# A two-layer cross-attention kernel: a new deal of maximum tiles, small items, VectorE's share and products of ones over 128 steps

**Profile.** The page is one execution under the profiler, slowest core; times in us unless marked ns, Lnnn a source line. Parts: engine busy times, 40 slices in busy tenths (PEclk is TensorE's granted clock), DMA queues, the critical chain, the costliest instruction groups (busy, mean ns, idle before and its releaser), DMA issues.

```text
span 261.7 us, 6823 instructions; the slowest of 8 cores (258.3 to 261.7 us)
## 1 busy us (share of the span) xinstructions
PE 236.5 (90%) x2088; PEld 143.4 (55%) x2088; DVE 202.5 (77%) x386; ACT 166.7 (64%) x213; POOL 80.6 (31%) x83
## 2 busy tenths in 40 slices
PE   5699998899999999979879989979999999999884
PEld 5565675565555555646655555645645445555442
DVE  4577879678779899899777899899879889886033
ACT  2553339676777676488546757578767577568970
POOL 8290596585229970142201000052141000100100
PEclk9999999999999999999988999999999999999999
DMA  5795069400664800000202000000022001010001
GB/s 129 243 240 103 1 147 245 96 13 11 194 132 105 186 19 5 2 14 5 71 23 63 23 4 20 4 12 9 12 84 71 4 12 24 3 54 22 21 24 40
DMA packets 11193, 16.28 MB, mean 62 GB/s; under 512 B 4296, under 2 KB 7688, under 8 KB 11160
## 3 DMA queue, kind: packets, MB, share of 16 engines
q1 hardware_dynamic: 10092, 13.15, 20.2%
q0 software_dynamic: 624, 1.64, 2.0%
q10 hardware_dynamic: 444, 1.06, 1.2%
HBM read 4.79 MB, written 0.52 MB: 20 GB/s over the span
## 4 chain that ended last, share of the span: by engine, by line
PE 66%; issue 9%; DMA 9%; DVE 9%; ACT 4%; POOL 1%; DVEq 1%; ACTq 0%; POOLq 0%; SPq 0%
PE ring L696 21%; PE po L825 20%; PE ps L802 10%; DVE negmax L1073 6%; PE ps L637 4%; DMA late<-w_qkv 4%; DMA q_stack<-q_split_next 3%; PE ring L657 3%; PE ring L645 3%; ACT probs L1004 2%; DMA q_stack<-q_split 1%; PE ps L728 1%; PE ring L673 1%; PE ring L704 1%; DVE nm_parts L1054 1%
## 5 line engine op out<-in xcount | busy, mean ns | idle before, releaser
L1073 DVE TENSOR_REDUCE negmax<-ring 128x1 f32<-128x512 f32 x256 | 162.3, 683 | 22.5 <-PE ring L696 20.9
L1004 ACT ACTIVATE probs<-ps 128x1024 f32<-128x1024 f32 x128 | 128.3, 1024 | 47.9 <-PE ps L802 47.1
L696 PE MATMUL ring<-k_stack,q_stack 64*128 64x512 f32 x256 | 94.9, 466 | 9.7 <-DVE negmax L1073 4.6
L802 PE MATMUL ps<-q_stack,k_stack 64*128 64x256 f32 x512 | 81.6, 307 | 2.5 <-ACT probs L1004 1.8
L696 PEld LDWEIGHTS ring<-k_stack,q_stack 64*128 64x128 f32 x256 | 41.9, 185 | 55.2 <-issue 53.2
L802 PEld LDWEIGHTS ps<-q_stack,k_stack 64*128 64x128 f32 x512 | 57.2, 186 | 9.9 <-issue 8.3
L825 PE MATMUL po<-probs,vx 128*32 128x256 f32 x768 | 55.6, 392 | 0.9 <-ACT o_raw L970 0.8
L825 PEld LDWEIGHTS po<-probs,vx 128*32 128x32 f32 x768 | 18.8, 109 | 17.4 <-issue 6.5
L1351 POOL TENSOR_TENSOR attn<-attn,dens 128x256 f32<-128x256 f32 x5 | 3.7, 731 | 64.4 <-DMA dens<-dinv 64.4
L825 PE MATMUL po<-probs,k_split 128*32 128x256 f32 x256 | 18.6, 388 | 0.0
L1285 POOL TENSOR_TENSOR rstd<-var,mhalf 128x2 f32<-128x2 f32 x4 | 2.9, 714 | 45.0 <-DVE var L1033 45.0
(11 more groups left out here) (129 smaller groups left out, 216.5 us busy)
## 6 DMA issues: line engine op xcount, KB each, us to landing
k_stack<-k_split SPq DMA_DIRECT2D x12, 256.0 KB, 4.1
k_stack<-k_split_next SPq DMA_DIRECT2D x9, 256.0 KB, 4.7
q_stack<-q_split SPq DMA_DIRECT2D x9, 128.0 KB, 2.4
attn<-o_raw SPq DMA_DIRECT2D x15, 64.0 KB, 2.0
q_stack<-q_split_next POOLq DMA_DIRECT2D x3, 256.0 KB, 6.8
q_stack<-q_split POOLq DMA_DIRECT2D x6, 128.0 KB, 2.4
dens<-dinv SPq DMA_DIRECT2D x20, 32.0 KB
probs<-ctxT SPq DMA_DIRECT2D x1, 512.0 KB, 6.2
```

The lines of the kernel that those rows point to most:

```text
L696: mm = nc.tensor.matmul(dst, q_stack[lane, 2 * g + j, at:at + P], k_stack[l][lane, 2 * g + j, BANK * kh:BANK * kh + BANK], start=True, sto ...
L802: mm = nc.tensor.matmul(ps[:, s % 2, i, HQ * j:HQ * j + HQ], k_stack[l][lane, 2 * g + j, P * kb:P * kb + P], q_stack[lane, 2 * g + j, HQ * ...
L1004: nc.scalar.activation(probs[:, s % PROBS, :], ps[:, s % 2].rearrange("p i n -> p (i n)"), ACT.Exp, scale=SCALE).then_inc(probs_ready, 1)
L1073: nc.vector.tensor_reduce(negmax[:, G % 2, kh, col:col + 1], src, AX.X, ALU.max, negate=True).then_inc(vector_emptied, 1)
```

**Starting point.**

| what | value |
|---|---|
| time, median of 3 runs | 263.59 us (263.06 to 265.01) |
| the profiled execution: its time, span of the slowest core | 263.48 us, 261.7 us (core 2) |
| spans of the 8 cores | 258.3 to 261.7 us |
| mean granted TensorE clock, cores 0 to 7 | 0.980, 0.987, 0.993, 0.992, 0.992, 0.987, 0.987, 1.000 |
| busy on core 2: TensorE, VectorE, ScalarE, GpSimd | 236.5, 202.5, 166.7, 80.6 us |
| chain of waits that ended last: TensorE, issue, DMA, VectorE, ScalarE | 66%, 9%, 9%, 9%, 4% of the span |

**Reference program.**

```python
# layer 0: x (512 x 256) attends to ctx (1024 x 256)
Q, K, V = x @ Wq.T + bq, ctx @ Wk.T + bk, ctx @ Wv.T + bv      # 16 heads of 16
attn = softmax(Q K^T / sqrt(16), axis=-1)
y = layernorm((attn @ V) @ W_o.T + b_o + x) * ln_gamma + ln_beta
# layer 1: y attends to ctx; the weights are cut to {-1, 0, 1} * gamma
bit_quant = lambda W: clip(round(W / (mean|W| + 1e-5)), -1, 1) * mean|W|
xn = layernorm(y) * gamma + beta
q, k, v = xn @ bit_quant(Wq).T + bq, ctx @ bit_quant(Wk).T + bk, ctx @ bit_quant(Wv).T + bv
out = y + softmax(q k^T * 16**-0.5) @ v @ bit_quant(Wo).T + bo
```

**Change tried.** Only tables of numbers change; no function does. The max tiles are dealt anew over the steps (234 tiles in the table before and after; by groups of 8 steps 14, 18, 16, 17, 15, 16, 16, 20, 13, 16, 12, 19, 18, 17, 5, 2 before and 15, 17, 17, 15, 16, 16, 16, 19, 13, 16, 14, 17, 19, 16, 7, 1 after). Small items move by one to five steps, and more steps put two items ahead of the products with the values. VectorE instead of ScalarE copies the transposed maxima of groups 2, 4, 9 and 15 and empties the bank ('v', 1, 0), so that it empties three of the four banks of layer two's values. The products of ones ahead of items become 18 in place of 12, and those at the start 10 in place of 8. (One more, in `BUSY_PLACED`, stays.)

```diff
-WARMING = 8
+WARMING = 10
-BETWEEN = (... (4, ('sk', 1, 0)), (7, ('sk', 1, 1)), ...)
+BETWEEN = (... (4, ('sk', 1, 1)), (7, ('sk', 1, 0)), ...)
-MAXT_LEAD = (3, 3, 3, 3, 3, 3, 5, 3, 4, 3, 3, 3, 3, 3, 3)
+MAXT_LEAD = (3, 3, 3, 3, 3, 3, 5, 3, 4, 4, 3, 3, 3, 3, 3)
-AHEAD = '22211240222112222221122222211222222112102121122221211222402112222221122222201422222112222221122222211222202112322221101223211222'
+AHEAD = '22211240222112222221122222211222222112102121122221211222402112222221102222201442222112222221122222211222202110322221101223221222'
-BEFORE_VALUES = '02022222240222200202222202022222040232220212221202022222020122220202222202022222000222220202222202022222020222120202222202012222'
+BEFORE_VALUES = '22122222241222202212222222122222241222222211222222120222221122212212222222122222201220222212222222122222221222222212222222112222'
-VALUES_TAKEN = '00020202020202020211111111111111110202020202020202020202020202020202020202021111112011111111111111111111111102020202020202020202'
+VALUES_TAKEN = '00020202020202020211102111111111111102020202020202020202020202020202020202022011112011111111111111111111111102020202020202020202'
-BUSY_BEFORE = {('xnT', 1): 1, ('q1', 1): 2, ('sq0',): 1, ('max', 0, 0, 0, 1, 0): 4, ('q0', 0): 2, ('xnT', 0): 1, ('sk', 0, 1): 1}
+BUSY_BEFORE = {('xnT', 1): 1, ('q1', 1): 3, ('max', 0, 0, 0, 1, 0): 4, ('q0', 0): 2, ('xnT', 0): 1, ('sk', 0, 1): 1, ('sq1',): 1, ('k', 1, 0, 0): 1, ('maxT', 8): 1, ('maxT', 0): 1, ('v', 0, 0): 2}
-TILES_OF = ("04031222402314222311223224031223",
-            "22230132201412241324131133130424",
-            "14021122104320242212004123240341",
-            "31402224023313230410000000020000")
+TILES_OF = ("04031223411322222213221413140132",
+            "24230122311302241324131133130423",
+            "14030032102430242222004223240231",
+            "32402224023213230330000100100000")
-GAM_STEP = 5
-K1_STEPS = (10, 12, 16, 20)
+GAM_STEP = 7
+K1_STEPS = (11, 12, 16, 20)
-QUANT_STEPS = (0, 9, 27, 27)
-BO_STEPS = (16, 83)
-RES_STEP = 11
-ADD_STEPS = (27, 30, 83, 90)
+QUANT_STEPS = (3, 14, 27, 30)
+BO_STEPS = (14, 85)
+RES_STEP = 13
+ADD_STEPS = (29, 31, 85, 87)
-COMPACT_SOON = (3, 4, 6)
-COMPACT_INVERT, COMPACT_SPREAD, COMPACT_DIVIDE = (5, 6, 13)
-INVERT_AFTER = {(0, 1): (3, 4, 5, 6), (1, 1): (4, 4, 5, 6), (3, 1): (-9, -4, -4, -4)}
-DIVIDE_AFTER = {(0, 1): (6, 7), (1, 1): (6, 7), (3, 1): (-3, -1)}
+COMPACT_SOON = (6, 3, 3)
+COMPACT_INVERT, COMPACT_SPREAD, COMPACT_DIVIDE = (5, 6, 16)
+INVERT_AFTER = {(0, 1): (4, 5, 5, 6), (1, 1): (4, 4, 5, 6), (3, 1): (-9, -5, -5, -4)}
+DIVIDE_AFTER = {(0, 1): (6, 7), (1, 1): (6, 6), (3, 1): (-4, -3)}
-TURN, SPLIT_X1, PROJECT_Q1, SPLIT_Q1, STACK_Q1 = (15, 16, 17, 18, 17)
+TURN, SPLIT_X1, PROJECT_Q1, SPLIT_Q1, STACK_Q1 = (15, 16, 17, 18, 18)
-AFTER_TILES = {('xnT', 0), ('o', 1, 1), ('k', 1, 0, 1), ('o', 2, 1), ('k', 1, 1, 0), ('xnT', 1), ('o', 2, 0), ('o', 0, 1), ('q1', 1), ('bo', 0)}
+AFTER_TILES = {('o', 0, 1), ('q1', 1), ('v', 0, 3), ('xnT', 1), ('k', 1, 0, 0), ('q1', 0), ('xnT', 0), ('o', 1, 1), ('o', 2, 1)}
-TO_VECTOR = {('v', 1, 1), ('v', 1, 3)}
+TO_VECTOR = {('v', 1, 1), ('maxT', 4), ('v', 1, 0), ('v', 1, 3), ('maxT', 2), ('maxT', 9), ('maxT', 15)}
```

More of the change, by code:

```diff
@@ L59 @@
 FIRST_TILES = 24
-BETWEEN = ((4, ('sq1',)), (4, ('sk', 1, 0)), (7, ('sk', 1, 1)), (8, ('k', 0, 1, 0)), (11, ('q0', 1)), (14, ('v', 0, 0)), (16, ('k', 0, 1, 1)), (17, ('maxT', 0)), (19, ('v', 0, 1)), (22, ('v', 0, 2)))
+BETWEEN = ((4, ('sq1',)), (4, ('sk', 1, 1)), (7, ('sk', 1, 0)), (8, ('k', 0, 1, 0)), (11, ('q0', 1)), (14, ('v', 0, 0)), (16, ('k', 0, 1, 1)), (17, ('maxT', 0)), (19, ('v', 0, 1)), (22, ('v', 0, 2)))
 V0_STEP = 5
-MAXT_LEAD = (3, 3, 3, 3, 3, 3, 5, 3, 4, 3, 3, 3, 3, 3, 3)
-AHEAD = '22211240222112222221122222211222222112102121122221211222402112222221122222201422222112222221122222211222202112322221101223211222'
+MAXT_LEAD = (3, 3, 3, 3, 3, 3, 5, 3, 4, 4, 3, 3, 3, 3, 3)
```

**Forecast.** The prediction took TensorE to bound the kernel where the change acts. Its terms, 2.2 + 0.4 - 3.3 - 0.6 = -1.3 us, gave 262.3 us, with a range of 259.0 to 266.2 us.

**Outcome.** New time over old: 1.0216, so slower.

The changed kernel takes 269.79 us (median; 267.68 to 270.75), the kernel before 263.3 us in the same comparison: a ratio of 1.0216, with a 95% interval of 1.0149 to 1.0283. It is slower; whether by more than 2% stays unclear. Ratios here are of mean times and leave out a few slow runs (up to 284.1 us). The profiled execution took 267.68 us, and its slowest core spanned 265.7 us (core 3).

What follows compares the result with a forecast made beforehand.

Steps and rivals of the forecast that it cites:

- TensorE bounds the kernel where the change acts: TensorE busy 30.03 of 32 us between 28 and 60 us; work added to its dense stretches is paid in full.
- The new deal gives back half of the 6.6 us that TensorE waits for VectorE, 3.3 us: TensorE's waits for VectorE's reductions (4.6 us) and split maxima (2.0 us): a more even deal saves 3.3 us.
- The moved normalisation and quantization steps count as nothing: Moved normalisation and quantization steps: counted as no change in time.
- The products bring 0.6 us of clock back: Stretch with granted clock 0.94: products keep TensorE active; full clock returns 1.8 us, a third counted for the slowest core.
- 2.2 us of the products are paid: Six added products of ones inside the run, 0.55 us each, 3.3 us together; 2.2 us put on the path.
- 0.4 us of VectorE's added work is paid: VectorE gains four copies and one bank, about 2.4 us in all; 0.4 us put on the path.
- The sentence for the slower side: All 3.3 us of products and 2.4 us of VectorE's work paid, half the gain kept: about 267.3 us; chance 0.22 (slower by over 1%).

**Why the prediction was wrong.**

The main cause of the 2.2% is the new order of the first 40 steps. With these steps put back, and the rest of the change kept, the kernel took 0.998 of the time before (0.9941 to 1.0019). The loss has two parts. On a core at full clock steps 8 to 40 took 57.0 us in place of 53.9 us, with TensorE's idle time up from 1.8 to 4.2 us, and the rest of the run was as long as before (152.7 us). And the clock fell more often on some core: the slowest core of a run rose by 5.1 us (262.3 to 267.4 us), 2.0 us more than the 3.1 us of the order itself.

**TensorE bounds the kernel where the change acts: right.** Idle time that the change added to TensorE between 52 and 110 us arrived at the end undiminished.

**The new deal gives back half of the 6.6 us that TensorE waits for VectorE, 3.3 us: this step failed, with the wrong sign.** On cores at full clock TensorE's waits for reductions and split maxima went from 6.3 to 7.0 us over the whole run. I read evenness from the sums over groups of eight steps. With only the deal of the first 40 steps and its orders of items and values changed, steps 8 to 40 took 57.2 us, against 54.0 us with these put back too, though they hold one tile fewer. The traces point to how many tiles meet within two or three steps: there are three banks, and in a run of tiles VectorE reduces one each 0.6 us. The new deal has 3, 4 and 1 tiles in steps 7 to 9 (2, 4 and 0 before) and four tiles in step 33 (two before). Step 8 grew from 0.92 to 1.61 us, and steps 33 and 34 together from 2.15 to 3.86 us. With the deal and its orders put back in the changed kernel, both returned to their old lengths, TensorE's idle time in steps 8 to 40 returned to 1.8 us, these steps took 54.6 us, and the time was 1.0056 of before. Crowding is shown for these single steps only: steps nearby with fewer tiles made up for part of it (steps 32 to 40 grew by 0.6 us), and the deal was not tried apart from the orders.

From step 40 on, where nothing was lost, the deal gave nothing back either. There TensorE's waits for split maxima fell from 2.0 to 0.8 us, but those for reductions rose from 3.8 to 4.5 us.

**The moved normalisation and quantization steps count as nothing: this step failed.** The quantization of the output weights, moved by three steps on GpSimd, met VectorE's split of one group's maxima (a tiny subtraction that takes their low parts). The split took 1.23 us in place of 0.16 us, on all eight cores over 1.2 us, and TensorE waited 1.19 us for it. With that one number put back the split took 0.16 us, steps 8 to 40 shrank by 1.0 us, and no core's clock fell near 91 us. The trace of before had shown the price: a split near 114 us took 0.97 us beside a GpSimd operation. With all small items of these steps put back, the time was 1.0082 of before, though steps 8 to 40 were still 57.2 us long: no core's clock fell near 54 or 91 us.

**The products bring 0.6 us of clock back: this step failed.** In the stretch from 130 to 160 us, where the prediction looked for it, one core of eight fell before (core 2) and one in the changed kernel (core 6). And other stretches lost: five of eight cores fell between 45 and 100 us, where no core of before began a fall. The falls near 91 us come behind a stretch in which TensorE stood waiting: in the eight profiled executions six of the 14 cores fell whose split was held up, and none of the 50 others. With the mean of the weights back at step 5 and layer two's first projection of keys back at step 10 (7 and 11 in the change), TensorE waited for the mean: three cores, which had already fallen near 42 us, fell again near 48 us behind a wait of 1.4 us; the other five had this wait too (1.1 to 1.3 us) and did not fall. The falls near 54 us have no such wait ahead of them: on a core that fell at 53.8 us the longest wait from 45 us on was 0.2 us. They came in kernels that have both the crowded step 8 and those two items at their late steps, and were absent when either was put back; what brings them about stays open. The Trainium skill (TensorE: Matmul & The Clock Gate, section "What's actually happening") states that a gate lowers TensorE's clock to half by how busy it has been; the records here agree, with granted clocks of 0.5 and 1.0 only.

**2.2 us of the products are paid: over-sized.** The kernel with the first 40 steps put back keeps all 18 and shows no cost (0.998); its steps 8 to 40, with one added product in them, took 0.1 us longer than before. Three of the six added products, which the prediction counted as inside the run, stand ahead of the first step. With the products of before in the changed kernel the ratio was 1.0135 (1.0059 to 1.0212), an interval that overlaps that of the whole change.

**0.4 us of VectorE's added work is paid: not seen in the time.** VectorE's busy time rose from 202.5 to 204.8 us, about what the four copies (0.41 us each) and the bank (0.96 us) add. TensorE has one new wait, 0.96 us near 136 us, for the bank that VectorE now empties, but the steps from 40 on took 152.7 us as before. The kernel with the first 40 steps back keeps the bank and two of the four copies and lost nothing. The copies of groups 2 and 4 were not tried alone.

The sentence for the slower side came nearer, with 267.3 us, but for the wrong reason: it had the products and VectorE's added work paid in full. That it came nearer is luck.

What stays open: which single digit of the deal costs how much, how much of it belongs to the orders of items and values, what lowers the clock near 54 us, and how the falls share out between the places. Both halves of the order were only tried whole, and each alone cost less (1.0082 and 1.0056) than both (1.0216).

**What to carry to other kernels.**

Sums over a stage do not show what a new deal of work over a small ring of buffers costs: here one tile fewer came with 3.2 us more. Look also at the crowding within two or three steps against the consumer's time for one buffer. When work moves on an engine that is far from busy, look at what it will run beside: a GpSimd operation moved by three steps cost 1 us on TensorE through a VectorE operation of 0.16 us. On eight cores the slowest decides, so a wait behind which the clock falls on some cores can cost more than its own length.

**What the runs showed of the hardware.**

A VectorE operation of 128x8 elements with two inputs took 1.21 to 1.25 us on all eight cores when it began within a GpSimd subtraction of two 128x512 tensors (1.26 us), and 0.16 us when it began behind it. In the kernel before, the same split had met a GpSimd operation's end and took 0.39 to 0.43 us on every core, a delay that TensorE hardly saw; a later one took 0.97 us on every core and ended with the GpSimd operation beside it.

Which cores fall could not be told from their waits: with the same 1.2 us wait near 88 us on all eight cores, three of them fell. Each fall in the middle of the run cost 1.1 to 1.6 us.
